# Experts fed with unscaled rows, their norm folded into weights and gates

## The diff under test

The rows are no longer scaled and turned back. The transposed sum of the first layer's output and the input, `xst`, is doubled straight into `dup`, from one of four buffers. Centering is folded into the experts' weights (CEN times WE, once before the loop), and the norm's factor is multiplied into the gates by GpSimd, for the experts; the bias uses the gates without it. So the split pieces hold two kinds of gates, and the bias takes two matmuls (`ebp`, `ebq`). The gate matmuls for VectorE rotate over three banks, the turned gates share the bank of the turned rows, and the matmuls of a step stand in two blocks.

```diff
-        if after(i, 2):
-            act.wait_ge(s.lg, i - 1)
-        nc.scalar.activation(side.rstd[par], side.ln[par], ACT.Exp, scale=-0.5).then_inc(s.rstd, 1)
-
-    def scale(dve, i, par):
-        dve.wait_ge(s.rstd, i + 1)
-        if after(i, 2):
-            dve.wait_ge(s.xsp, i - 1)
-        nc.vector.tensor_tensor(heads(tiles(side.xT[par])), heads(centered()), rstd_of(par, C), ALU.mult).then_inc(s.norm, 1)
...
-    xin, tst, xst, xs = [[cut(CH) for _ in range(2)] for _ in range(4)]
-    side = NormSide(cen=m.PS01, sq=cut(CH), xT=[cut(CH) for _ in range(2)], ssum=[cut(8) for _ in range(2)],
-                    ln=[cut(8) for _ in range(2)], rstd=[cut(8) for _ in range(2)])
+    sel, ebp, ebq, idb = bf(2 * (E // 2) * P), bf(P), bf(P), bf(P)
+    ebr, ebh = [cut(P) for _ in range(2)], bf(P)
+    xin, tst = [[cut(CH) for _ in range(2)] for _ in range(2)]
+    xst = [cut(CH) for _ in range(SIDES)]
+    rstd4 = cut(SIDES * 2 * T)
+    side = NormSide(cen=m.PS01, sq=cut(CH), ssum=[cut(8) for _ in range(2)], ln=[cut(8) for _ in range(2)],
+                    rstd=[rstd4[:, four * 2 * T:(four + 1) * 2 * T] for four in range(SIDES)])
...
-    gtP = m.PS[2][:, 0:256].bitcast(BF16)
     turnP = m.PS[3]
-    gbP = m.PS[4:7]
+    gtP = turnP[:, 0:256].bitcast(BF16)
+    gbD, gbG = [m.PS[2], m.PS[4], m.PS[5]], m.PS[6]
     moP = m.PS[7]
...
-                i, two, four, _ = chunk(k, u, 4)
+                i, _, four, _ = chunk(k, u, 4)
                 if live(i):
 
                     if after(i, SIDES - 1):
                         sp.wait_ge(s.gcp, 2 * (i - SIDES + 1) + 1)
                     else:
-                        sp.wait_ge(s.xs, i + 1)
+                        sp.wait_ge(s.xa, i + 1)
                     for h in range(2):
                         for to in range(2):
                             sp.dma_start(dup[four][h][to * C:(to + 1) * C, :],
-                                         xs[two][h * C:(h + 1) * C, :]).then_inc(dupd[four], 16)
-                i, two, _, _ = chunk(k, u, 7)
+                                         xst[four][h * C:(h + 1) * C, :]).then_inc(dupd[four], 16)
+                i, two, four, _ = chunk(k, u, 7)
                 if live(i):
                     sp.wait_ge(s.xa, i + 1)
-                    sp.dma_start(m.X[:, cols(i)], xst[two]).then_inc((s.xb0, s.xb1)[two], 16)
+                    sp.dma_start(m.X[:, cols(i)], xst[four]).then_inc((s.xb0, s.xb1)[two], 16)
...
-                    nc.gpsimd.tensor_tensor(xst[two], xst[two], xin[two], ALU.add).then_inc(s.xa, 1)
-                i, _, _, pair = chunk(k, u, 4)
+                    nc.gpsimd.tensor_tensor(xst[four], xst[four], xin[two], ALU.add).then_inc(s.xa, 1)
+                i, _, four, pair = chunk(k, u, 4)
                 if is_odd(u, 4) and live(i):
-
+                    factor = rstd4[:, four // 2 * G:(four // 2 + 1) * G]
                     pool.wait_ge(s.next, LINKS * pair + 5)
                     nc.gpsimd.tensor_tensor(gate, oh1, oh2, ALU.add).then_inc(s.g, 1)
                     pool.wait_ge(s.g, SPLITS * pair + 1)
@@ -808,16 +803,22 @@
                     nc.gpsimd.tensor_tensor(gate, gate, ex, ALU.mult).then_inc(s.g, 1)
                     pool.wait_ge(s.g, SPLITS * pair + 2)
                     pool.wait_ge(s.next, LINKS * (pair + 1))
-                    nc.gpsimd.tensor_tensor(e3(gate), e3(gate), spread(rec, E), ALU.mult).then_inc(s.g, 1)
+                    nc.gpsimd.tensor_tensor(
+                        gates[:, n:3 * n].rearrange("p (c g e) -> p c g e", c=2, e=E),
+                        e3(gate).unsqueeze(1).to_broadcast([P, 2, G, E]),
+                        rec.unsqueeze(1).unsqueeze(3).to_broadcast([P, 2, G, E]), ALU.mult).then_inc(s.g, 1)
                     pool.wait_ge(s.g, SPLITS * pair + 3)
+                    nc.gpsimd.tensor_tensor(e3(gates[:, 0:n]), e3(gates[:, n:2 * n]), spread(factor, E),
+                                            ALU.mult).then_inc(s.g, 1)
+                    pool.wait_ge(s.g, SPLITS * pair + 4)
                     if after(i, 2):
                         pool.wait_ge(s.gtp, 2 * pair)
-                    nc.gpsimd.tensor_tensor(part(0, 3), copies(gate, 3), zeros(3), ALU.add).then_inc(s.g, 1)
-                    pool.wait_ge(s.g, SPLITS * pair + 4)
-                    nc.gpsimd.tensor_tensor(f3(r1), f3(gate), part(0, 1)[:, :, 0, :], ALU.subtract).then_inc(s.g, 1)
-                    nc.gpsimd.tensor_tensor(part(1, 3), copies(gate, 3), part(0, 3), ALU.subtract).then_inc(s.g, 1)
-                    pool.wait_ge(s.g, SPLITS * pair + 6)
-                    nc.gpsimd.tensor_tensor(part(2, 2), copies(r1, 2), part(1, 2), ALU.subtract).then_inc(s.g, 1)
+                    nc.gpsimd.tensor_tensor(part(0, 3), copies(gates, 3), zeros(3), ALU.add).then_inc(s.g, 1)
+                    pool.wait_ge(s.g, SPLITS * pair + 5)
+                    nc.gpsimd.tensor_tensor(copies(rest, 2), copies(gates, 2), part(0, 2), ALU.subtract).then_inc(s.g, 1)
+                    nc.gpsimd.tensor_tensor(part(1, 3), copies(gates, 3), part(0, 3), ALU.subtract).then_inc(s.g, 1)
+                    pool.wait_ge(s.g, SPLITS * pair + 7)
+                    nc.gpsimd.tensor_tensor(part(2, 2), copies(rest, 2), part(1, 2), ALU.subtract).then_inc(s.g, 1)
...
             def step(k, u):
                 gates_out(k, u, ND)
-                i, two, _, _ = chunk(k, u, 5)
-                if live(i):
-                    act.wait_ge(s.xsp, i + 1)
+                i, two, four, pair = chunk(k, u, 7)
+                if live(i):
+                    act.wait_ge(s.gn, i + 1)
+                    if after(i, SIDES):
+                        act.wait_ge(s.cen, i - SIDES + 1)
+                        act.wait_ge((s.xb0, s.xb1)[two], 16 * (pair - 1))
+                        act.wait_ge(*dup_done(k, u, 7 - SIDES))
+                    nc.scalar.copy(xst[four], turnP[:, :]).then_inc(s.te, 1)
+                i, two, _, _ = chunk(k, u, 6)
+                if live(i):
+                    norm.square(act, i)
+                gates_out(k, u, ND + 1)
+                i, two, _, _ = chunk(k, u, 2)
+                if live(i):
+                    act.wait_ge(s.gtp, i + 1)
                     if after(i, 2):
-                        act.wait_ge(*dup_done(k, u, 3))
-                    nc.scalar.copy(xs[two], turnP[:, :]).then_inc(s.xs, 1)
-                gates_out(k, u, ND + 1)
+                        act.wait_ge(s.mo, NU // 2 * (i - 1))
+                    nc.scalar.copy(gT[two], gtP[:, :]).then_inc(s.gt, 1)
                 i, _, _, pair = chunk(k, u, 4)
                 if is_odd(u, 4) and live(i):
                     act.wait_ge(s.next, LINKS * pair + 1)
                     nc.scalar.activation(e2, mx2, ACT.Exp).then_inc(s.ex, 1)
-                i, two, _, _ = chunk(k, u, 7)
-                if live(i):
-                    act.wait_ge(s.gn, i + 1)
-                    if after(i, 2):
-                        act.wait_ge(s.cen, i - 1)
-                        act.wait_ge((s.xb0, s.xb1)[two], 16 * chunk(k, u, 7)[3])
-                    nc.scalar.copy(xst[two], turnP[:, :]).then_inc(s.te, 1)
-                i, _, _, _ = chunk(k, u, 6)
-                if live(i):
-                    norm.square(act, i)
-                i, two, _, _ = chunk(k, u, 2)
-                if live(i):
-                    act.wait_ge(s.gtp, i + 1)
-                    if after(i, 2):
-                        act.wait_ge(s.mo, NU // 2 * (i - 1))
-                    nc.scalar.copy(gT[two], gtP[:, :]).then_inc(s.gt, 1)
-                i, two, _, _ = chunk(k, u, 6)
-                if live(i):
-                    norm.rstd(act, i, two)
+                i, two, four, pair = chunk(k, u, 6)
+                if live(i):
+                    norm.rstd(act, i, two, four, (s.g, SPLITS * (pair - 2) + 4))
                 i, two, _, _ = chunk(k, u, 8)
                 if live(i):
...
-                    if q >= 2 or after(i, 1):
-                        pe.wait_ge(s.xgd, ND * i + q - 1)
-                    nc.tensor.matmul(gbP[q % 2][:, :], sel[:, q * P:(q + 1) * P], gT[two], start=True,
+                    if q >= 3 or after(i, 1):
+                        pe.wait_ge(s.xgd, ND * i + q - 2)
+                    nc.tensor.matmul(gbD[q % 3][:, :], sel[:, q * P:(q + 1) * P], gT[two], start=True,
                                      stop=True).then_inc(s.bcd, 1)
...
             def step(k, u):
-                i, two, _, _ = chunk(k, u, 5)
-                if live(i):
-                    pe.wait_ge(s.norm, i + 1)
-                    if isinstance(i, int) and i + 1 < NCH:
-                        pe.wait_ge(s.te, i + 2)
-                    elif not isinstance(i, int):
-                        pe.wait_ge(s.te, i + 2)
-                    for t in range(T):
-                        mm = nc.tensor.transpose(turnP[:, t * P:(t + 1) * P], side.xT[two][:, t * P:(t + 1) * P], m.w("I"))
-                    mm.then_inc(s.xsp, 1)
```

(163 more changed lines are left out.)

24 lines of the change are left out of this document (11 added, 13 removed).

## The computation

```python
t = _to_tokens(x)
t = t + _L0_ffn_ref(_ln_t(t), ...)      # B, N, D, C, E, K = (8, 4096, 64, 64, 8, 2)

def _ln_t(v, eps=1e-05):
    m = jnp.mean(v, axis=-1, keepdims=True)
    s = jnp.var(v, axis=-1, keepdims=True)
    return (v - m) / jnp.sqrt(s + eps)

def _L0_ffn_ref(x, router_w, router_b, expert_w, expert_b):
    router_probs = jax.nn.softmax(x @ router_w + router_b, axis=-1)
    top_p, top_i = jax.lax.top_k(router_probs, K)
    top_p = top_p / jnp.sum(top_p, axis=-1, keepdims=True)
    expert_out = jnp.einsum('bnd,edc->bnec', x, expert_w) + expert_b
    gathered = jnp.take_along_axis(expert_out, top_i[..., None], axis=2)
    return jnp.einsum('bnk,bnkc->bnc', top_p, gathered)
```

## Where the time went without the edit

| what | before |
|---|---|
| device time, median of 3 | 853.19 us (852.8 to 853.68) |
| the profiled execution: time, span | 854.71 us, 852.9 us |
| busy over the span: TensorE, VectorE, ScalarE, GpSimd | 724.5, 682.0, 505.9, 414.0 us |
| expert matmuls (L916), busy | 138.0 us |
| `weigh` on VectorE (L999), busy | 128.8 us |
| `weigh` on GpSimd (L791), busy | 81.7 us |
| gate matmuls (L896), busy | 62.5 us |

### Its profile

The page is one execution under the profiler, slowest core; times in us unless marked ns, Lnnn a source line. Parts: engine busy times, 40 slices in busy tenths (PEclk is TensorE's granted clock), DMA queues, the critical chain, the costliest instruction groups (busy, mean ns, idle before and its releaser), DMA issues. The chain is left out here.

```text
span 852.9 us, 17789 instructions
## 1 busy us (share of the span) xinstructions
PE 724.5 (85%) x4242; PEld 410.6 (48%) x4266; DVE 682.0 (80%) x1925; ACT 505.9 (59%) x1116; POOL 414.0 (49%) x823
## 2 busy tenths in 40 slices
PE   6999994883579999999999997999995899977960
PEld 4666662222444344344344321777773455536850
DVE  5999996793368888989888875677774799978995
ACT  3666661325777787887887521566661456556960
POOL 4555550001257556666566652566560466650560
PEclk9999997895579999999999999799997999998995
DMA  4212200003344434434434221221210444420018
GB/s 140 76 64 72 73 26 1 1 0 109 102 123 122 124 102 123 117 105 123 123 99 123 74 50 42 82 76 74 76 49 1 173 173 172 172 100 1 0 56 339
DMA packets 40672, 78.00 MB, mean 91 GB/s; under 512 B 5424, under 2 KB 5552, under 8 KB 40496
## 3 DMA queue, kind: packets, MB, share of 16 engines
q1 hardware_dynamic: 40624, 77.46, 28.9%
HBM read 18.71 MB, written 16.78 MB: 42 GB/s over the span
## 5 line engine op out<-in xcount | busy, mean ns | idle before, releaser
L916 PE MATMUL PS<-YA 128*64 128x512 f32 x512 | 138.0, 618 | 1.7 <-issue 1.5
L999 DVE TENSOR_TENSOR YA<-PS,YA 128x512 f32<-128x512 f32 x192 | 128.8, 674 | 12.5 <-PE PS L896 10.7
L791 POOL TENSOR_TENSOR YA<-YA 128x512 f32<-128x512 f32 x64 | 81.7, 1297 | 88.8 <-ACT YA L832 88.3
L874 ACT ACTIVATE YA<-YA,small 64x256 f32 (+1 forms) x128 | 106.9, 835 | 4.1 <-issue 1.5
L317 POOL TENSOR_TENSOR YA<-YA 128x512 f32<-128x512 f32 x64 | 66.8, 1043 | 58.3 <-DVE YA L304 30.8
L271 DVE BATCH_NORM_STATS2 YA<-PS 128x6 f32<-128x64 f32 x512 | 72.9, 214 | 24.5 <-PE PS L263 23.9
L800 POOL TENSOR_TENSOR YA<-YA 128x512 f32<-128x512 f32 x32 | 40.8, 1274 | 99.3 <-ACT YA L853 98.1
L896 PE MATMUL PS<-YA 128*128 128x512 bf16 x175 | 62.5, 387 | 11.5 <-DVE YA L999 9.4
L414 PE MATMUL PS<-YA,W 128*128 128x512 f32 (+1 forms) x128 | 66.2, 599 | 0.0
L308 ACT ACTIVATE YA<-YA,W 128x8 f32<-128x8 f32 x64 | 19.3, 301 | 72.6 <-POOL YA L291 72.6
L832 ACT COPY YA<-PS 128x512 f32<-128x512 f32 x64 | 37.5, 585 | 37.2 <-PE PS L916 34.4
(11 more groups left out here) (199 smaller groups left out, 1786.7 us busy)
## 6 DMA issues: line engine op xcount, KB each, us to landing
X<-YA SPq DMA_DIRECT2D x64, 256.0 KB, 2.3
YA<-YA SPq DMA_DIRECT2D x128, 128.0 KB, 2.4
X<-x_dram SPq DMA_DIRECT2D x32, 256.0 KB, 2.8
YA<-x_dram SPq DMA_DIRECT2D x32, 256.0 KB, 2.8
YA<-X SPq DMA_DIRECT2D x32, 256.0 KB, 2.3
x_scratch<-YA SPq DMA_DIRECT2D x32, 256.0 KB, 2.3
out_dram<-X SPq DMA_DIRECT2D x16, 512.0 KB, 5.1
W<-wpk_dram SPq DMA_DIRECT2D x1, 1032.0 KB, 6.3
```

The source lines that it names most:

```text
L791: nc.gpsimd.tensor_tensor(xg[q], xg[q], dup[four][q % 2], ALU.mult).then_inc(s.xgp, 1)
L874: ins = nc.scalar.activation(tst[two][odd * C:(odd + 1) * C, :].rearrange("p (r h c) -> p c r h", h=2, c=C)[:, :, :, h], Yr[q, cols(a, C), ...
L916: mm = nc.tensor.matmul(moP[h * C:(h + 1) * C, :], mw("WE")[:, e * C:(e + 1) * C], xg[2 * e + h], start=False, stop=(e == E // 2 - 1), ski ...
L999: nc.vector.tensor_tensor(xg[q], gbP[q % 2][:, :], dup[four][q % 2], ALU.mult).then_inc(s.xgd, 1)
```

## Expected

TensorE and VectorE were taken to bound the expert stage together, at 9.1 us a chunk. With 8.4 us over 31 periods, 853.2 - 22 + 1 = 832 us was forecast, range 820 to 847 us.

## Measured

New time over old: 1.0277, so slower.

The changed kernel is slower: a median of 877.73 us (875.56 to 883.44) against 853.43 us, a ratio of 1.0277 with a 95% interval of 1.0253 to 1.0301.

The account below looks back on a forecast made before the run.

Parts of the forecast that it names:

- Most of the VectorE saving should reach the end.: Expert stage: two removed handoffs were waits and a third gate bank lets TensorE run ahead, so most of 0.67 us counts.
- VectorE falls from 8.04 to 7.37 us a chunk: Expert stage, VectorE: removing the scaling of the rows takes 0.67 us of work off each chunk.
- TensorE loses a turn back and gains a bias pass: Expert stage, TensorE: four turns back go, about 0.66 us per chunk, and one more bias pass comes, 0.38 us.
- its period of 8.3 us: Expert stage, per chunk: 0.67 us off both engines and 0.1 us off the waits, before the allowance for GpSimd.
- GpSimd's longer split, 0.1 us a chunk: Expert stage, gate split: about 1.1 us more per pair and a late start; 0.1 us per chunk allowed, giving 8.4 us.
- The strongest way to slower: Expert stage: shared bank makes TensorE, ScalarE, GpSimd wait in a ring; late gates give 9.4 us, 863 us; slower 0.11.
- The clock: Expert stage, TensorE: granted clock of 1.00 in the window from 350 to 450 us before the change.
- The saving itself: Expert stage: 31 periods each 0.7 us shorter, 8.4 us a chunk, save 22 us; longer preparation costs about 1 us.

## Review

### Why the prediction was wrong

**The main cause.** The change made TensorE turn the rows as the first act of its step. The rows come from ScalarE's filling (four activations, 3.4 us), which stands behind the norm's factor, which needs VectorE's sums, which stand behind VectorE's products, which need gate matmuls that TensorE issues after the turn. That is a ring through three engines within one step, and each of the 14 turns between 308 and 441 us waited 1.33 to 2.33 us for the filling. Steps there took 10.20 us, against 9.12 us before. With nothing altered but ScalarE's order, the filling ahead of the factor, the time fell from 877.73 to 839.01 us, and the steady steps from 9.96 to 8.51 us. With TensorE's order altered instead, so that the turn comes later in its step (a block of expert matmuls and one copy of ScalarE moved with it), the wait for the filling fell from 154.8 to 2.1 us over the stage, the time to 847.83 us, and the steady steps to 9.16 us. Each cuts the ring at another place, and everything else of the change stayed in.

**"Most of the VectorE saving should reach the end."** The prediction took the VectorE work that the change removes, 0.67 us a chunk, straight off the period. This is the step that failed. I summed what left each engine, and took the waits of the kernel before as those that would go. They did: the 22.3 us of weight loads waiting for VectorE fell to 4.1 us. But I did not ask of each moved instruction when its inputs would be there. The rows that held the answer were on the timeline of the kernel before: there the filling ended at 409.44 us, just as TensorE's next step began (409.46 us), and the turn came only at 411.73 us. A turn moved to the head of the step loses that slack of 2.3 us. The filling also came later, as the gate matmuls that VectorE's products need now stand behind the turn: it began 5.3 to 5.8 us after the head of TensorE's step in the kernel before, and 5.8 to 6.8 us after it in the changed kernel's steps at full clock. VectorE's small routing operations are in that path too: of two like steps, the one in which such an operation on 128x128 took 0.66 us lasted 9.97 us, the one in which it took 0.28 us 9.61 us.

**VectorE falls from 8.04 to 7.37 us a chunk.** It did not. The scaling did go, 32 x 0.675 = 21.6 us. But with the steady period of each kernel, a chunk had 8.07 us of VectorE's busy time before (88.47 us in 100, every 9.12 us), 7.92 us in the changed kernel (77.69, every 10.20 us) and 8.06 us with ScalarE's order altered (94.75, every 8.51 us). Over the whole kernel busy time went from 682.0 to 676.1 us and, with the order altered, to 684.6 us. One part of the reason is that small routing operations got longer: nine lines of them add up to 66.4 us before, 71.4 us in the changed kernel and 82.9 us with the order altered. The two groups below are one and the same operation over all its 16 calls, in the changed kernel and in that with the altered order.

```profile
L1023 DVE SCALAR_TENSOR_TENSOR work<-work 128x128 f32<-128x128 f32 x16 | 4.7, 292 | 0.5
```

```profile
L1023 DVE SCALAR_TENSOR_TENSOR work<-work 128x128 f32<-128x128 f32 x16 | 17.0, 1065 | 0.6
```

Another part is that instructions back to back overlap a little in the record (three products in a row took 1.89 us, where one takes 0.68 us), and fewer stand so in the changed kernel: the durations of all VectorE lines fell by 17.3 us in sum (745.6 to 728.3 us), where busy time fell by 5.9 us.

**TensorE loses a turn back and gains a bias pass.** Both terms are right: 23.3 us of turns back went and 12.3 us of bias passes came. But by the prediction's own figures they leave 0.66 - 0.38 = 0.28 us a chunk, and its period of 8.3 us took 0.67 us off both engines. TensorE's busy time did fall by 0.64 us a chunk (8.63 us before, 7.99 us with ScalarE's order altered), because of a term that the sum did not have: the expert matmuls, now in blocks of eight (1.94 us for a block, where four took 1.08 us before), fell from 138.0 to 123.8 us, 0.44 us a chunk.

**GpSimd's longer split, 0.1 us a chunk.** Its busy time rose by 15.7 us, 1.0 us per pair, as estimated (1.1 us). In the changed kernel it hid behind the ring: matmuls waited 2.0 us for it in the whole stage. It is felt once the ring is cut by ScalarE's order, with 12.9 us in 15 waits.

**The strongest way to slower** had the right form, a ring, but other stations and too small a size: 9.4 us a chunk and 863 us, where the steady part took 9.96 us a chunk and the kernel 877.73 us. Its stations were the bank that the turned rows and the turned gates share, and late gates. Both stayed in the kernel with ScalarE's order altered, which took 839.01 us, so neither was the cause.

**The clock.** The prediction took a granted clock of 1.00 for given. Four steps in 14 had 0.85, and a pair of steps with such a one took 1.82 us longer. That is half of what the steps between 308 and 450 us lost, and 7.3 of the 22.4 us that the stage grew from first to last turn. With the waits for the filling gone, by either order, the granted clock from 350 to 450 us was 1.00.

**The saving itself.** Without the ring it came near: 22 us predicted, and 15.8 us measured with ScalarE's order altered (839.01 us beside 854.77 us), in turns 8.51 us apart where 8.4 us had been forecast. This was in part luck. VectorE's work did not shrink (8.07 to 8.06 us a chunk); its idle time did, from 1.05 to 0.45 us a step, and TensorE's work fell mostly by the expert matmuls, which nobody had counted.

What stays open: the split of the loss between ring and clock was read from the steps of one trace, not tested by an experiment. So is what the change is worth with the turn later in the step: its steady steps, 9.16 us, are no shorter than the 9.10 us of the kernel before, and its gain (847.83 us beside 854.77 us) lies in the first six, 38.5 against 45.7 us, which no run took apart.

### What to carry to other kernels

When a change moves an instruction to another place in a pipelined step, take from the timeline before it the time between the end of its last input and its own start: that is the most that it can move forward without waiting, here 2.3 us, and a busy share of 80% or a list of waits doesn't show it. Then follow its consumers around all engines once; if the path comes back to its input within the same step, the period can't be shorter than its length, and a short repair is to change the order on one engine so that the long producer doesn't wait inside the path. Judge a restructured kernel after its order has been fitted again: here the same set of operations took 877.73 or 839.01 us by the order of two blocks on ScalarE. And judge a repair by the pipeline's steady steps and its start apart: the two here took 839.01 and 847.83 us, but only the first has shorter steady steps than the kernel before.

### What the runs showed of the hardware

Small operations of VectorE got long beside GpSimd. In the kernel with ScalarE's order altered, two lines of the timeline:

```profile
394.43 2.55 POOL L786 TENSOR_TENSOR YA<-YA 128x512 f32<-128x512 f32 x2
394.45 1.40 DVE L1016 SCALAR_TENSOR_TENSOR work<-work,YA 128x128 f32<-128x128 f32 x1
```

VectorE's operation on 128x128, both inputs in SBUF, took 1.40 us from 0.02 us after the start of GpSimd's product on 128x512, of which one takes 1.3 us; its like (L1023 above) took 0.29 us on average in the changed kernel. L1016 itself took 0.75 us on average there and 1.12 us here. Products with one input in PSUM stayed at 0.63 to 0.69 us in the changed kernel and in this one. The Trainium skill, "SBUF — State Buffer", section "SBUF: two separate sides", says that the port pair that VectorE and GpSimd share is an exclusive lock held for a whole instruction, among others against VectorE operations with two SBUF inputs. By that rule, the trace agrees: 1.40 us is one such GpSimd instruction and little more. No run here changed this overlap alone.

Waits of about 2 us at the same place went with a lowered clock in some steps and not in others. In the changed kernel the steps with 0.85 began after an idle time of TensorE of 2.11, 2.12, 2.02 and 2.33 us (at 327.42, 367.98, 388.98 and 429.58 us), but after 2.23, 2.02 and 2.01 us (at 308.24, 348.81 and 400.52 us) it had 1.00. With the filling in eight pieces it had 1.00 after idle times of up to 2.69 us (at 316.14 us). So the length of the wait alone does not tell which steps are slowed.
